# Depthwise 7x7 convolution with two neighbouring taps in one product: channels stored twice, one column apart, and 64 output columns for each half of the batch

**Profile.** The page is one execution under the profiler, slowest core; times in us unless marked ns, Lnnn a source line. Parts: engine busy times, 40 slices in busy tenths (PEclk is TensorE's granted clock), DMA queues, the critical chain, the costliest instruction groups (busy, mean ns, idle before and its releaser), DMA issues. The chain is left out here.

```text
span 3080.1 us, 66922 instructions
## 1 busy us (share of the span) xinstructions
PE 2612.2 (85%) x23264; PEld 2040.5 (66%) x23264; DVE 1966.5 (64%) x8599; ACT 1670.0 (54%) x5755; POOL 869.3 (28%) x1499
## 2 busy tenths in 40 slices
PE   4467888899999999999999999999987787886767
PEld 3355666677777777777777777777766664554656
DVE  5466776777767777777777777777644324555454
ACT  1145665666666666666666666666654323443333
POOL 2233333333333333333333333333321000000444
PEclk9667776788888888888888888888886688998888
DMA  2000000000010000000000100000000001000000
GB/s 103 8 24 18 19 19 19 19 21 22 23 31 19 20 20 19 20 19 20 21 22 25 29 20 19 20 20 19 20 17 10 2 5 26 1 1 1 9 9 12
DMA packets 54048, 59.26 MB, mean 19 GB/s; under 512 B 26576, under 2 KB 45136, under 8 KB 53328
## 3 DMA queue, kind: packets, MB, share of 16 engines
q1 hardware_dynamic: 53712, 54.99, 6.0%
HBM read 42.37 MB, written 4.19 MB: 15 GB/s over the span
## 5 line engine op out<-in xcount | busy, mean ns | idle before, releaser
L1063 ACT ACTIVATE r_wk<-psL 64x16 f32<-64x16 f32 x1024 | 190.0, 186 | 616.8 <-PE psL L1053 599.8
L1077 DVE TENSOR_TENSOR_SCAN r_c<-r_wk 64x24 f32<-64x24 f32 x1024 | 243.1, 237 | 416.0 <-ACT r_wk L1063 408.1
L1052 PEld LDWEIGHTS psL<-r_h,lv 128*64 128x64 f32 x2048 | 233.0, 161 | 346.7 <-DVE r_h L1082 226.8
L1157 PE MATMUL psL<-img,dg 128*128 128x128 f32 x2646 | 451.2, 313 | 0.0
L1052 PE MATMUL psL<-r_h,lv 128*64 128x8 f32 x2048 | 322.8, 230 | 136.3 <-DVE r_h L1082 134.4
L1157 PEld LDWEIGHTS psL<-img,dg 128*128 128x128 f32 x2646 | 376.4, 214 | 13.5 <-issue 3.9
L1054 PE MATMUL psL<-r_h,lv 128*64 128x8 f32 x2048 | 326.0, 232 | 0.0
L1053 PE MATMUL psL<-r_h,lv 128*64 128x8 f32 x2048 | 304.5, 221 | 0.0
L1082 DVE SCALAR_TENSOR_TENSOR r_h<-r_wk,r_tc 64x8 f32<-64x8 f32 x1024 | 197.4, 193 | 110.0 <-ACT r_tc L1068 94.3
L1068 ACT ACTIVATE r_tc<-r_c 64x8 f32<-64x8 f32 x1024 | 215.5, 210 | 87.6 <-DVE r_c L1077 43.7
L1053 PEld LDWEIGHTS psL<-r_h,lv 128*64 128x64 f32 x2048 | 252.6, 171 | 0.0
(11 more groups left out here) (376 smaller groups left out, 6420.9 us busy)
## 6 DMA issues: line engine op xcount, KB each, us to landing
accb<-acc_in SPq DMA_DIRECT2D x64, 512.0 KB, 4.5
a_xy<-a_E SPq DMA_DIRECT2D x512, 16.0 KB, 1.8
W<-pack_in SPq DMA_DIRECT2D x1, 3165.0 KB, 14.0
x6d<-X SPq DMA_DIRECT2D x64, 32.0 KB
out_x<-X SPq DMA_DIRECT2D x32, 64.0 KB, 1.6
X<-x_in SPq DMA_DIRECT2D x1, 1856.0 KB, 18.0
W<-pack_in SPq DMA_DIRECT2D x1, 1331.0 KB, 5.7
X<-x_in SPq DMA_DIRECT2D x1, 192.0 KB
```

Of the source, the lines that this page charges most:

```text
L1052: nc.tensor.matmul(psL[0:64, par, c:c + LB], lv[:, 0], h, start=False, stop=False, skip_group_check=True)
L1063: nc.scalar.activation(o, psL[0:64, par, c:c + 2 * LB].rearrange("p (g b) -> p g b", b=LB), ACT.Tanh).then_inc(sem("r_gi"), 1)
L1077: v.tensor_tensor_scan(r_c3[:, t % 2, :], r_wk[:, 0:24], r_wk[:, 30:54], 0.0, ALU.mult, ALU.add).then_inc(sem("r_c"), 1)
L1157: last = nc.tensor.matmul(o, dg[:, ky * KT + kx], rows[:, :, ky, kx:kx + IMG], start=(n == 0), stop=(n == KT * KT - 1))
```

**Timings so far.**

| | before |
|---|---|
| time, median of 3 runs | 3081.92 us (3073.76 to 3086.57) |
| the profiled execution | 3081.93 us, its span 3080.1 us |
| TensorE matmul (PE) busy | 2612.2 us, 85% of the span |
| TensorE weight load (PEld) busy | 2040.5 us, 66% |
| VectorE (DVE) busy | 1966.5 us, 64% |
| ScalarE (ACT) busy | 1670.0 us, 54% |
| GpSimd (POOL) busy | 869.3 us, 28% |
| convolution products of L1157 | 451.2 us busy |
| ScalarE idle before the LSTM's tanh (L1063), waiting for the product of L1053 | 599.8 us over 1024 steps |
| mean granted TensorE clock | 0.825 |

**Task.**

```python
x = x + _L0_conv_ref(_ln_c(x), ...)      # Mamba-2, two blocks
t = t + _L0_ffn_ref(_ln_t(t), ...)       # eight experts
x = x + _L1_conv_ref(_ln_c(x), acc1)
t = t + _L1_ffn_ref(_ln_t(t), ...)       # mixture of experts
x = x + _L2_conv_ref(_ln_c(x), acc2)
t = t + _L2_ffn_ref(_ln_t(t), ...)       # LSTM
x = x + _L3_conv_ref(_ln_c(x), ...)      # 7x7 depthwise convolution, then attention
t = t + _L3_ffn_ref(_ln_t(t), ...)       # mixture of experts

def _L2_ffn_ref(...):                    # inside the scan over all image positions
    i_t = sigmoid(xi_t + h @ V_i); f_t = sigmoid(xf_t + h @ V_f)
    g_t = tanh(xg_t + h @ V_c);    o_t = sigmoid(xo_t + h @ V_o)
    c_new = h * c + i_t * g_t
    h_new = o_t * jnp.tanh(c_new)

def _L3_conv_ref(x, dw_kernel, ...):     # x [8, 32, 32, 64], dw_kernel 7x7 for each channel
    y = lax.conv_general_dilated(x, kern, window_strides=(1, 1), padding='SAME',
                                 feature_group_count=c)
    y = jax.nn.relu(y)
    y = (y - bn_mean) * (bn_gamma / jnp.sqrt(bn_var + BN_EPS)) + bn_beta
    # q, k, v, softmax attention, projection
```

**Change tried.** The image is stored twice in the 128 partitions: channels in partitions 0 to 63, and the same channels moved by one column in partitions 64 to 127, separately for each half of the batch. So a diagonal pair of 64x64 blocks, 128x64, holds two neighbouring taps of a row of the kernel, and a row of seven taps is four products (the last with zeros in its lower half). Each product is issued twice, for the half j=0 to output columns 0 to 63 and for j=1 to 64 to 127: 28 x 2 products of 128x64 with 128 columns instead of 49 of 128x128. The layer norm ahead writes its output twice, two transposes stand in place of one, and two copies of 64x256 in place of one of 128x128. The image takes twice the room; the biases of later layers leave the packed weights' place in SBUF and come with a small load of their own. The slots of the tables stay as they are: a slot that had two taps has one pair.

```diff
+TAP_PAIRS = [(ky, kx) for ky in range(KT) for kx in range(0, KT, 2)]
...
-        img = resident("img", P, B4, PADI, PADI)
+        img = resident("img", P, J, B4, PADI, PADI)
...
-        dg = ctx.enter_context(nc.sbuf_tensor("dg", [P, KT * KT, P], F32))
+        dg = ctx.enter_context(nc.sbuf_tensor("dg", [P, len(TAP_PAIRS), C], F32))
...
-            nc.tensor.transpose(psC[:, 1, 2 * P:3 * P], p_ln["xn"][:].rearrange("p j c -> p (j c)"), ident).then_inc(sem("p_xT"), 1)
+            for j in range(J):
+                last = nc.tensor.transpose(psC[:, 1, (2 + j) * P:(3 + j) * P], p_xn[:, j].rearrange("p d c -> p (d c)"), ident)
+            last.then_inc(sem("p_xT"), 1)
...
-            yield from ln_vector(dve, "p", p_ln, X[:, i], i + 1)
+            yield from ln_vector(dve, "p", p_ln, X[:, i], i + 1, dup=True, out=p_xn)
...
-            nc.scalar.activation(img[:, :, i + 3, 3:3 + IMG], psC[:, 1, 2 * P:3 * P].rearrange("p (b t) -> p b t", b=B4), ACT.Copy)\
-                .then_inc(sem("x6_free"), 1)
-
-        TAPS = [(ky, kx) for ky in range(KT) for kx in range(KT)]
-        TAP_GROUPS = (11, 1, 7, 3, 2, 1, 3, 2, 1, 6, 8, 4)
+            for s in range(2):
+                half = slice(64 * s, 64 * s + 64)
+                last = nc.scalar.activation(img[half, :, :, i + 3, 3 - s:3 - s + IMG].rearrange("p j b t -> p (j b) t"),
+                                            psC[half, 1, 2 * P:4 * P].rearrange("p (n t) -> p n t", t=IMG), ACT.Copy)
+            last.then_inc(sem("x6_free"), 1)
+
+        TAP_GROUPS = (6, 1, 4, 2, 1, 1, 2, 1, 1, 3, 4, 2)
...
-                for c, (ky, kx) in enumerate(TAPS[n:n + count]):
-                    if c and c % 2 == 0:
+                for c, (ky, kx) in enumerate(TAP_PAIRS[n:n + count]):
+                    if c:
                         yield
-                    last = nc.tensor.matmul(o, dg[:, ky * KT + kx], rows[:, :, ky, kx:kx + IMG], start=(n == 0), stop=(n == KT * KT - 1))
+                    for j in range(J):
+                        last = nc.tensor.matmul(o[64 * j:64 * j + 64], dg[:, n], rows[:, j, :, ky, kx:kx + IMG],
+                                                start=(n == 0), stop=(n == len(TAP_PAIRS) - 1))
                     n += 1
...
             def edge(ky, kx, r0, r1, **flags):
-                return nc.tensor.matmul(EDGE[:, :, r0:r1], dg[:, ky * KT + kx], img[:, :, LAST_ROW + r0 + ky:LAST_ROW + r1 + ky, kx:kx + IMG], **flags)
+                for j in range(J):
+                    last = nc.tensor.matmul(EDGE[64 * j:64 * j + 64, :, r0:r1], dg[:, TAP_PAIRS.index((ky, kx))],
+                                            img[:, j, :, LAST_ROW + r0 + ky:LAST_ROW + r1 + ky, kx:kx + IMG], **flags)
+                return last
...
+            sp.dma_start(late_rows, pack_in[0:1, NMAIN:]).then_inc(sem("b_late"), 16)
```

More of the change, by code:

```diff
@@ L27 @@
 PADI = IMG + KT - 1
+TAP_PAIRS = [(ky, kx) for ky in range(KT) for kx in range(0, KT, 2)]
+PAIRS = (KT + 1) // 2
 LB = 8
@@ L67 @@
 NFIRST = COL[FIRST][1]
+NMAIN = COL["br"][1]
 NBIAS0 = sum(_c for _, _, _c in BIASES)
@@ L199, in build @@
         X = resident("X", P, NT, J, C)
-        W = resident("W", P, NPACK)
+        W = resident("W", P, NMAIN)
         ident = W[:, COL["ident"][1]:COL["ident"][1] + 128]
@@ L252, in sb @@
             return phase1.enter_context(nc.sbuf_tensor(name, list(shape), F32))
-        brest = dg[0:65].rearrange("p k c -> p (k c)")[:, 0:NBIAS]
+        brest = dg[0:65].rearrange("p k c -> p (k c)")
+        late_rows = brest[0:1, 0:NPACK - NMAIN]
         a_st = sb("a_st", P, J, 6); a_mv = sb("a_mv", P, J, 2); a_rs = sb("a_rs", P, J)
@@ L306, in build @@
         r_hT = sb("r_hT", 64, B, TT)
-        p_ln = lnbuf("p")
+        p_ln = lnbuf("p"); p_xn = sb("p_xd", P, J, 2, C)
         pow_m = epst[:, 0:2]
@@ L1139, in conv_dve @@
                     ky = 3 * i + n
-                    nc.vector.tensor_tensor(dg[:, ky * KT:(ky + 1) * KT], bc(ident, 1, KT), bc(w128("dw", ky * KT, (ky + 1) * KT), 2, P), ALU.mult)\
-                        .then_inc(sem("diag"), 1)
+                    nc.vector.memset(dg[64:P, ky * PAIRS + PAIRS - 1], 0.0)
+                    for half in range(2):
+                        r, m = slice(64 * half, 64 * half + 64), PAIRS - half
+                        last = nc.vector.tensor_tensor(dg[r, ky * PAIRS:ky * PAIRS + m], bc(ident[r, r], 1, m),
+                                                       bc(w128("dw", ky * KT + half, (ky + 1) * KT)[r, ::2], 2, C), ALU.mult)
+                    last.then_inc(sem("diag"), 1)
         def conv_pe(pe, i, par):
             o = psL[:, 1 - par, 0:P].rearrange("p (b t) -> p b t", b=B4)
-            rows = img[:, :, i:i + KT, :] if isinstance(i, int) else img[:, :, bass.ds(i, KT), :]
+            rows = img[:, :, :, i:i + KT, :] if isinstance(i, int) else img[:, :, :, bass.ds(i, KT), :]
             n = 0
@@ L1153, in conv_pe @@
                     settle(pe)
-                for c, (ky, kx) in enumerate(TAPS[n:n + count]):
-                    if c and c % 2 == 0:
+                for c, (ky, kx) in enumerate(TAP_PAIRS[n:n + count]):
+                    if c:
                         yield
-                    last = nc.tensor.matmul(o, dg[:, ky * KT + kx], rows[:, :, ky, kx:kx + IMG], start=(n == 0), stop=(n == KT * KT - 1))
+                    for j in range(J):
+                        last = nc.tensor.matmul(o[64 * j:64 * j + 64], dg[:, n], rows[:, j, :, ky, kx:kx + IMG],
+                                                start=(n == 0), stop=(n == len(TAP_PAIRS) - 1))
                     n += 1
-            assert n == KT * KT
+            assert n == len(TAP_PAIRS)
             last.then_inc(sem("cv_mm"), 1)
@@ L1168, in edge @@
             def edge(ky, kx, r0, r1, **flags):
-                return nc.tensor.matmul(EDGE[:, :, r0:r1], dg[:, ky * KT + kx], img[:, :, LAST_ROW + r0 + ky:LAST_ROW + r1 + ky, kx:kx + IMG], **flags)
+                for j in range(J):
+                    last = nc.tensor.matmul(EDGE[64 * j:64 * j + 64, :, r0:r1], dg[:, TAP_PAIRS.index((ky, kx))],
+                                            img[:, j, :, LAST_ROW + r0 + ky:LAST_ROW + r1 + ky, kx:kx + IMG], **flags)
+                return last
             def row27(ky, kx):
-                return nc.tensor.matmul(ROW27, dg[:, ky * KT + kx], img[:, :, LAST_ROW - 1 + ky, kx:kx + IMG],
-                                        start=(ky == 0 and kx == 0), stop=(ky == KT - 1 and kx == KT - 1))
+                for j in range(J):
+                    last = nc.tensor.matmul(ROW27[64 * j:64 * j + 64], dg[:, TAP_PAIRS.index((ky, kx))], img[:, j, :, LAST_ROW - 1 + ky, kx:kx + IMG],
+                                            start=(ky == 0 and kx == 0), stop=(ky == KT - 1 and kx == KT - 1))
+                return last
+            KX = range(0, KT, 2)
             if n == 0:
@@ L1177, in edge_pe @@
                 pe.wait_ge(sem("x6_free"), NT - 2)
[L1178 to L1181, removed]
+                for t in range(2 * PAIRS):
+                    yield 2 + 1.5 * t
+                    ky, kx = TAP_PAIRS[t]
+                    edge(ky, kx, 0, 4, start=(t == 0), stop=False, skip_group_check=True)
+                    for ky, kx in TAP_PAIRS[3 * t:3 * t + 3]:
                         row27(ky, kx)
@@ L1185, in edge_pe @@
                 pe.wait_ge(sem("x6_free"), NT - 1)
-                for kx in range(KT):
-                    if kx == 3:
+                for kx in KX:
+                    if kx == 4:
                         yield 30.5
@@ L1203, in edge_act @@
                 act.wait_ge(sem("edge"), 1)
-                nc.scalar.activation(img[:, :, LAST_ROW - 1, 3:3 + IMG], ROW27, ACT.Relu)
+                nc.scalar.activation(img[:, 0, :, LAST_ROW - 1, 3:3 + IMG], ROW27, ACT.Relu)
         def conv_act(act, i, par):
@@ L1210, in conv_act @@
             settle(act)
-            nc.scalar.activation(img[:, :, i, 3:3 + IMG], psL[:, 1 - par, 0:P].rearrange("p (b t) -> p b t", b=B4), ACT.Relu)\
+            nc.scalar.activation(img[:, 0, :, i, 3:3 + IMG], psL[:, 1 - par, 0:P].rearrange("p (b t) -> p b t", b=B4), ACT.Relu)\
                 .then_inc(sem("cv_ev"), 1)
@@ L1270, in _ @@
             sp.dma_start(X[:, 0:3], x_in[:, 0:3]).then_inc(sem("x_in"), 16)
-            sp.dma_start(W[:, NFIRST:], pack_in[:, NFIRST:]).then_inc(sem("w_late"), 16)
+            sp.dma_start(W[:, NFIRST:], pack_in[:, NFIRST:NMAIN]).then_inc(sem("w_late"), 16)
+            sp.dma_start(late_rows, pack_in[0:1, NMAIN:]).then_inc(sem("b_late"), 16)
             sp.dma_start(X[:, 3:], x_in[:, 3:]).then_inc(sem("x_late"), 16)
@@ L1381, in split_biases @@
             def split_biases(names, c0, c1, base):
-                rest = W[0:1, COL[names[0][0]][1]:COL[names[0][0]][1] + c1 - c0]
+                rest = late_rows if base else W[0:1, COL[names[0][0]][1]:COL[names[0][0]][1] + c1 - c0]
                 st = Steps(dve, sem(f"bias_steps{base}"), 0, 5)
```

(5 more changed lines are left out.)

**Outcome.** New time over old: 1.0062, so slower.

The kernel after takes 3101.76 us (median of 17 runs, 3085.14 to 3109.34), the kernel before 3080.63 us on the same chips (17 runs, 3073.76 to 3087.83): ratio 1.0062, 95% interval 1.0051 to 1.0074, so 19 us or 0.6% slower by the ratio. The profiled execution of after was the fastest of its 17 (3085.14 us, span 3083.3 us), so its stages sum to less of a difference than the medians show. Each experiment further down has runs of before of its own beside it, and the ratio to these is the safer figure where two changed kernels are compared.

The account below looks back on a forecast made before the run. The prediction took the pace to be set by TensorE and the LSTM's round trip in turns. From 3082 us it took 19 us for the turns and 8 us behind the LSTM: 3055 us, range 2965 to 3125 us.

Parts of the forecast that it names:

- A row of the convolution falls from 16.7 to 10.4 us of TensorE time: Convolution on TensorE: about 28 pairs at 0.37 us a row, so 6 us less work in each of 27 turns, 170 us.
- I take 0.7 us net per turn: Turns with a convolution: of 6 us less TensorE work each, only 0.7 us net reaches the end, 19 us in all.
- The strongest way to the other side: Turns with convolution: clock loses more than work gains, 71.3 us a turn, 54 us more less 8, 3128 us; slower 0.3.
- The side work gives back about 0.5 us a turn: Each turn: one more transpose and one more ScalarE copy give back about 0.5 us of the TensorE saving.
- Behind the LSTM 8 us are saved: Last convolution rows, where nothing overlaps: four products of kx in place of seven, some 8 us less.
- Turns without any convolution last 73.4 us, those with one 69.3 us: Five turns without convolution against 26 with: leaving out the whole convolution doesn't make a turn shorter.

**Why the prediction was wrong.**

The change replaces 49 products of 128x128 per row by 28 pairs of 128x64. I had forecast 3055 us, 26 us less than before; the kernel got 19 us slower by the ratio of 1.0062. The measured 3101.76 us lay inside my range, but on the other side of the time before than the one I had forecast.

**The main cause** is where the shortened taps stand. At the start of each turn TensorE has, besides the LSTM's short products, nothing but taps to do until VectorE delivers the feed-forward layer's normalized input, and its granted clock is at 0.50 there. Before, ten taps covered that wait but for 0.2 us in the mean. The five pairs in their place are done sooner, TensorE stands idle for 1.95 us in every full turn, and in most turns the clock is at 0.50 for longer: in the mean 29.0 us of a full turn in place of 20.6 us. A full turn took 71.7 us in place of 70.5 us. What shows it is a kernel with exactly the work of after, in which two pairs instead of one stand in each of the first five slots and none in the last five: 3010.04 us, 92 us less than after, with 24.5 us of a full turn at 0.50. The first five pairs done twice, pure extra work at that place, brought 3011.28 us; five pairs done twice at a later place of the turn brought 3109.06 us.

With more taps at the start of the turn the granted clock was 0.84 in the mean of 1000 to 1400 us where after had 0.80. As much more work at the later place left it at 0.79.

**That the longer low clock costs time** shows inside the kernel after: all its full turns have the same work and the pause of 1.95 us, yet the four with 21 us at the low clock last 68.5 us and the five with 37 us last 74.4 us. That is 5.9 us for 16 us, 0.37 us for each. With five pairs moved forward a full turn is 3.1 us shorter; 4.5 us less at the low clock are 4.5 x 0.37 = 1.7 us of it. What makes the rest wasn't taken apart: the pause is 1.4 us shorter in the mean, and the last five slots of the turn are empty. The shorter pause alone is not likely to be it, as in that same kernel the turns with a pause of over 1 us last 68.5 us and those with none 68.6 us.

Step by step:

- *A row of the convolution falls from 16.7 to 10.4 us of TensorE time.* It measured 320.0 / 27 = 11.9 us, so the saving was 4.9 us a turn where I had 6.3. A price of 0.37 us for a pair, taken where the granted clock was 1.00 (from 1456.77 to 1457.14 us), was too low for those pairs that run at 0.50: at the start of a turn (930.91 to 932.43 us of after, clock 0.50) eleven of their records, two pairs and three quarters, took 1.52 us, which is 0.55 us a pair. The two halves of a pair together cost 0.42 us (320.0 us for 756 pairs), less than the 0.68 us of two products of before (451.2 us for 1323): the trace has 320.0 us, and 56 products a row one after another at the price of before would be an estimated 56 / 49 of 451.2, 516 us.
- **The step that failed is "I take 0.7 us net per turn"**, a saving, for which I had no row. No run shows it: a full turn became 1.2 us longer, 25 us over 22 turns of the profiled executions, and the mean granted clock fell from 0.825 to 0.788. I had taken the clock as a matter of how densely a turn is filled. That was my estimate, and ten more products a turn at the later place, which left the clock at 0.789, speak against it. I had not looked for the one place where TensorE would run dry, though the trace of before already showed the wait there: up to 0.6 us with the taps, and 3.06 us in each of the five turns without them.
- *The strongest way to the other side is a turn of 71.3 us, 2 us longer, and 3128 us.* A turn of 71.7 us was measured, but that this is so close is luck in part: the full turns of before last 70.5 us and not 69.3, so they became 1.2 us longer and not 2.
- *The side work gives back about 0.5 us a turn.* Right: put into the kernel before alone it cost 0.4 us a turn, 10 us in all (3089.23 us).
- *Behind the LSTM 8 us are saved.* Too small: the last turns and the last rows of the convolution, up to the first read of the finished image, took 30 us less. TensorE was busy for 53.3 of the 60 us from 2440 us on before and for 44.0 after. The saving comes from what the change does to the last five rows: with 21 taps a row left out of the other rows alone, this stretch took 349.0 us, with the side work alone 350.0 us, and 350.7 us before against 320.9 us after.
- *Turns without any convolution last 73.4 us, those with one 69.3 us.* The sign was right and the one to follow, the size was misread. As the mark of a turn serves the product of L1028, which runs once a turn. The 73.4 us run from the mark of the first turn (275.8 us) to the first tap (642.9 us), which stands 6.5 us behind the mark of its own turn (636.4 us); from mark to mark it is 72.1 us. The 69.3 us have the shorter last turns in them; full turns last 70.5 us. So the difference is 1.6 us and not 4.1. With 21 of 49 taps left out of before and nothing else changed, full turns took 73.5 us and the kernel 3143.36 us, 63 us more by its ratio of 1.0204 (3078.11 us beside it).

What stays open: what exactly makes the clock rise, and whether it is the idle time at the start of the turn or the work missing ahead of it that delays the rise. A pause of up to 1.2 us came and went in the kernel with five pairs moved forward, and the low clock stayed at some 24 us in each full turn; with 21 taps left out, every full turn had a pause of 1.3 us, and the low clock lasted 33.0 us in the mean. The turns of after took one of several courses with the same instructions, so something besides the program plays a part, perhaps the moment at which the pause falls; no run here shows it. Nor was the clock changed by itself, so the 0.37 us is what goes along with it.

**What to carry to other kernels.**

Before making work on TensorE cheaper, look at what stands right behind it: if that is a wait that the work was covering, the saving can turn into a pause, here of 1.95 us a turn, and less work at that place can cost more than the pause is long, as with 21 taps left out: a pause of 1.3 us, a turn 3.0 us longer. Read the granted clock by stretches of the repeated unit, and see whether its repetitions last equally long (from mark to mark of one and the same line); when equal programs differ in time, compare their clocks. Then move the cheaper work to the place of the pause, as here, where moving five pairs turned 0.6% slower into 2.3% faster.

**What the runs showed of the hardware that I had not expected.**

- Less work made the kernel slower: 21 of 49 products a row left out, 27 rows, and 2.0% more time, with the granted clock down from 0.825 to 0.773.
- Ten more products of 128x64 in each turn made it 90 us faster at one place (3101.76 to 3011.28 us) and gained nothing at another (3109.06 us, by the ratios 13 us more than after).
- The granted clock stayed at 0.50 while the records showed TensorE busy for 4.00 of 4.00 us in two windows in a row (1218 to 1226 us of after). Busy time on the page was no sign there that the clock would rise.
- A pause of 1.0 to 1.2 us of TensorE cost nothing that can be seen: in the kernel with five pairs moved forward, turns with it lasted 68.5 us and turns without it 68.6 us.
- The same program took turns of 68 to 75 us, and its runs spread over 24 us where before spread over 14 us.
